# State-space stage: the skip term D x on GpSimd instead of TensorE

## The chip, the cores and the metric

The kernel runs on one core of a Trainium2 chip. TensorE multiplies matrices and writes to PSUM; VectorE, ScalarE and GpSimd work on tiles of 128 partitions in SBUF, the first two also in PSUM; SyncE issues most transfers. The engines run side by side, each through its own queue in order, and wait for one another on semaphores. The metric is the device time of one execution in microseconds, the median of several runs.

## The reference, cut to what matters

A model of six stages: expert layer, linear recurrence, expert layer, expert layer, state-space stage, expert layer, on x of 2 batches x 2048 tokens x 256 channels. The change lies in the state-space stage. Cut to it:

```python
x = xBC[..., :D_SSM]                       # after the causal convolution and silu; 8 heads of 64
dtp = jax.nn.softplus(dt + dt_bias)
xd = x4 * dtp[..., None]                   # x4: x split in heads
y = _ssd(xd, dA, Bm, Cm)                   # Y_diag (inside a chunk) + Y_off (from the chunks before)
y = y + D[None, None, :, None] * x4        # the skip term
t = y * jax.nn.silu(z)
yn = t * jax.lax.rsqrt(jnp.mean(t * t, axis=-1, keepdims=True) + EPS) * norm_w
return yn @ W_out.T
```

## The kernel before, in words

The stage (`ssd`) takes 128 tokens of each of the 2 batches in one step j, so that 16 steps run through the sequence; n = 2 j + b counts the tiles. Each engine has a hand-written order of work (`body`) which a loop repeats (`units`: two steps written out, a loop over pairs, the rest written out). Waits on semaphores are the only other order. Step j finishes chunk j and already projects, convolves and gates chunk j + 1.

Of one tile, in the order of data:

- TensorE transposes xs (x after convolution) into tok_ps and forms C B^T in gb_ps (`chunk_in`, L1552 to L1556). ScalarE copies both out, x_tok (L1317) and gb (L1321).
- TensorE in `skip_and_before`: xs times skip_diag, a diagonal matrix of D built once on GpSimd (L1157), into bank yd_ps, four float32 matmuls that open its accumulation (L1563); then C times the state into yo_ps (L1566).
- VectorE: xd = x_tok dt (`scale_in`, L1433, both inputs in SBUF), y = yo_ps from_start (`off_diagonal`, L1440, one input in PSUM).
- GpSimd in `to_state`: xdd = xd to_end (L1204), then the decay of the state (L1208). Then the inverse norm (`inverse_rms`, L1194, L1197), its share of the convolution of j + 1 (`convolve`, L1184 tap, L1188 sum), at the end of the step the pick of cumulative sums (L1169, L1171) and `carry` (L1178).
- TensorE in `decays` (L1574, L1578), ScalarE's exponentials (L1329, with minus_cs as the bias), VectorE's two scores = decay gb (`scores`, L1449, both inputs in SBUF), TensorE's `within` (L1588), which adds score xd to yd_ps, and `chunk_state` (L1596).
- VectorE in `gated`: y = yd_ps + y (L1463), state = yo_ps + state (L1466), u = y zs (L1471, both inputs in SBUF). Then ScalarE squares u (L1306), TensorE transposes and projects it, VectorE adds the result to x (`finish`, L1425).

Between these VectorE convolves five blocks of chunk j + 1 (L1409, three steps of 128 x 256 each, both inputs in SBUF): one block in the first half of the step, two ahead of the scores of batch 1, two behind them. At the end of the step it normalises the x of the next one (xn, L1389), which TensorE transposes (L1520).

Of the kernel before, what the change touches and what calls it, by code (L numbers as in the profile page):

```python
# [14 lines left out]
P = 128  # L15
# [997 lines left out]
def ssd(g, x, tiles, name, pending):  # L1013
# [16 lines left out]
    with ExitStack() as ctx:  # L1030
# [11 lines left out]
        dt_bias, a_log, d_skip = (st.sb(n, [P, H]) for n in ("dt_bias", "a_log", "d_skip"))  # L1042
        skip_diag = st.sb("skip_diag", [P, XB, P])
        tri = st.sb("tri", [P, P])
# [18 lines left out]
        zs = st.sb("zs", [P, 2, B, DI])  # L1063
        x_tok, xd, xdd, y, u = (st.sb(n, [P, B, DI]) for n in ("x_tok", "xd", "xdd", "y", "u"))
        gb = st.sb("gb", [P, B, 2 * P])
# [20 lines left out]
        xd_done, xdd_done, decayed = sem("xd_done"), sem("xdd_done"), sem("decayed")  # L1086
        score_done = sem("score_done")
        decay_put, decay_got = [sem(f"decay_put{q}") for q in range(2)], [sem(f"decay_got{q}") for q in range(2)]
# [57 lines left out]
        def _(pool):  # L1146
# [7 lines left out]
            pool.wait_ge(loaded, 16 * N_LOADED)  # L1154
            g.wait_constants(pool)
            for c in range(XB):
                nc.gpsimd.tensor_tensor(heads(skip_diag[:, c, :]), heads(g.ident[:]), d_skip[:, 2 * c:2 * c + 2]  # L1157
                                        .unsqueeze(2).broadcast_to([P, 2, HD]), ALU.mult)
            pool.wait_ge(w_hi, 1)
# [40 lines left out]
            def to_state(j, b):  # L1200
                n, t = j * B + b, tile_of(j, b)
                pool.wait_ge(xd_done, n + 1)
                at_least(pool, sum_put, n - 1)
                nc.gpsimd.tensor_tensor(heads(xdd[:, b, :]), heads(xd[:, b, :]), per_head(to_end, t),  # L1204
                                        ALU.mult).then_inc(xdd_done, 1)
                pool.wait_ge(before_put, n + 1)
                at_least(pool, state_done, n - 1)
                nc.gpsimd.tensor_tensor(heads(state[:, b, :]), heads(state[:, b, :]), per_head(chunk_decay, t),  # L1208
                                        ALU.mult).then_inc(decayed, 1)
# [20 lines left out]
        def _(act):  # L1230
# [82 lines left out]
            def chunk(j, b):  # L1313
                n = j * B + b
                act.wait_ge(tok_put, n + 1)
                at_least(act, xd_done, n - 1)
                nc.scalar.copy(x_tok[:, b, :], tok_ps[:]).then_inc(tok_got, 1)  # L1317
                act.wait_ge(gb_put, n + 1)
                at_least(act, score_done, (n - 1) * 2)
                at_least(act, sum_put, n - 1)  # L1320
                nc.scalar.copy(gb[:, b, :], gb_ps[:, 0:2 * P]).then_inc(gb_got, 1)  # L1321
# [41 lines left out]
        def _(dve):  # L1363
# [95 lines left out]
            def gated(j, par, b):  # L1459
                n = j * B + b  # L1460
                dve.wait_ge(within_put, n + 1)
                dve.wait_ge(off_done, n + 1)
                nc.vector.tensor_tensor(y[:, b, :], yd_ps[:], y[:, b, :], ALU.add).then_inc(y_done, 1)  # L1463
                dve.wait_ge(sum_put, n + 1)
                dve.wait_ge(decayed, n + 1)
                nc.vector.tensor_tensor(state[:, b, :], yo_ps[:], state[:, b, :], ALU.add).then_inc(state_done, 1)  # L1466
                dve.wait_ge(y_done, n + 1)
                dve.wait_ge(zs_done[b], j + 1)
                at_least(dve, sq_done, n - 1)
                at_least(dve, uT_put, n - 1)  # L1470
                nc.vector.tensor_tensor(u[:, b, :], y[:, b, :], zs[:, par, b, :], ALU.mult).then_inc(u_done, 1)  # L1471
# [34 lines left out]
        def _(pe):  # L1506
# [50 lines left out]

            def skip_and_before(j, b):

                n = j * B + b  # L1560
                at_least(pe, y_done, n)
                for c in range(XB):
                    nc.tensor.matmul(yd_ps[:, c * P:(c + 1) * P], xs[:, c, b, :], skip_diag[:, c, :], start=(c == 0),  # L1563
                                     stop=False, skip_group_check=True)
                at_least(pe, state_done, n)
                nc.tensor.matmul(yo_ps[:], xs[:, XB + 1, b, :], state[:, b, :], start=True, stop=True).then_inc(before_put, 1)  # L1566
# [15 lines left out]
            def within(j, b):  # L1582
                n = j * B + b
                pe.wait_ge(score_done, 2 * n + 2)
                pe.wait_ge(xd_done, n + 1)
                for h in range(H):
                    cols = slice(h * HD, (h + 1) * HD)
                    mm = nc.tensor.matmul(yd_ps[:, cols], score[:, b, h, :], xd[:, b, cols], start=False,  # L1588
                                          stop=(h == H - 1), skip_group_check=True)
                mm.then_inc(within_put, 1)  # L1590
# [34 lines left out]
            def body(j, par, first, last):  # L1625
# [6 lines left out]
                if not last:  # L1632
                    transpose_x(j + 1)
                skip_and_before(j, 0)
                pe.wait_ge(csT_got, j + 1)
# [10 lines left out]
                chunk_in(j, 1)  # L1646
                skip_and_before(j, 1)
                decays(j, 1)
# [1023 lines left out]
```

## Time and profile before

| | |
|---|---|
| time, median of 3 runs | 3163.07 us (3162.6 to 3170.5) |
| the profiled execution | 3172.31 us, span 3170.5 us |
| TensorE matmul, weight load | busy 79%, 66% |
| VectorE, ScalarE, GpSimd | busy 65%, 40%, 37% |
| loop of the stage | about 2477 to 2885 us, 16 steps |

Times in the trace count from the start of the span. PE is a matmul, PEld a weight load, DVE VectorE, ACT ScalarE, POOL GpSimd. A float32 matmul appears as two passes. The eight PSUM banks of the stage are all named s_ssd_bank, so lines tell them apart. The clock is that which the chip granted TensorE, as a share of its higher level of 2.4 GHz.

### The profile page before, as it was taken

To read this page: it belongs to the slowest core of one execution; us is meant where nothing else is said; L and a number is where in the kernel's file an instruction comes from. 1 tells how busy PE (TensorE), PEld (TensorE's weight loads), DVE (VectorE), ACT (ScalarE), POOL (GpSimd) and SP (SyncE) were. 2 spreads that over 40 slices of the span, in tenths; PEclk is the share of its full clock that TensorE was granted. 3 is DMA by queue.
4 is the path that set the end of the run, shared out by engine and by line. 5 is a ranking of instruction groups with operands and counts; after the bars stand their busy time and mean duration, and the time that the engine had idled before them with its cause. 6 is when DMAs were issued, how large, how long until landed. Compare 5 with 4: busy or idle time off the path is not lost. (4 is left out here: it accounts for less than half of the span.)

```text
span 3170.5 us, 97415 instructions
## 1 busy us (share of the span) xinstructions
PE 2491.7 (79%) x36800; PEld 2083.0 (66%) x36800; DVE 2056.6 (65%) x5137; ACT 1257.5 (40%) x3380; POOL 1165.7 (37%) x1283
## 2 busy tenths in 40 slices
PE   6769993577777778777695999318996899996999
PEld 6767772566656656666684877316775788885776
DVE  4576662777677677664458766447864677775776
ACT  3365552333333333331345555211112677774110
POOL 2215453545445445321220555565202455552000
PEclk9889996798998898987898999758995999997999
DMA  5114442100000000000220444422000000000000
GB/s 157 44 31 141 140 140 74 29 24 20 21 24 21 22 22 24 17 4 4 77 71 6 138 141 140 125 76 68 26 1 29 1 1 0 0 0 27 14 21 20
DMA packets 120872, 154.10 MB, mean 49 GB/s; under 512 B 20362, under 2 KB 102682, under 8 KB 120450
## 3 DMA queue, kind: packets, MB, share of 16 engines
q0 software_dynamic: 26016, 71.08, 8.0%
q1 hardware_dynamic: 94434, 77.07, 7.7%
q8 instruction: 304, 4.98, 0.7%
q14 instruction: 118, 0.97, 0.1%
HBM read 98.01 MB, written 50.07 MB: 47 GB/s over the span
## 5 line engine op out<-in xcount | busy, mean ns | idle before, releaser
L571 POOL DMA_INDIRECT s_ffn_xg<-xn_rows,s_ffn_row_index x286 | 270.7, 946 | 460.7 <-PE s_ffn_xT_ps L762 249.5
L2282 DVE STREAM_TRANSPOSE s_attn_S<-s_attn_o 128x128 f32<-128x128 f32 x256 | 79.2, 309 | 262.1 <-PE s_attn_o L2463 255.5
L2463 PE MATMUL s_attn_o<-s_attn_MQ,s_attn_S 32*32 32x40 f32 x8192 | 151.5, 210 | 99.7 <-issue 62.2
L410 PE MATMUL s_ffn_y_ps<-s_ffn_w_hi,s_ffn_xT_hi 128*128 128x512 f32 x512 | 217.7, 425 | 1.8 <-DVE s_ffn_odd L942 1.8
L196 PE MATMUL s_ffn_xT_ps<-ident,s_ffn_en_xn 128*128 128x128 f32 x256 | 59.8, 321 | 187.7 <-DVE s_ffn_en_xn L165 185.5
L410 PE MATMUL s_ffn_y_ps<-s_ffn_w_lo,s_ffn_xT_hi 128*128 128x512 f32 x512 | 205.3, 401 | 0.0
L410 PE MATMUL s_ffn_y_ps<-s_ffn_w_hi,s_ffn_xT_lo 128*128 128x512 f32 x512 | 205.2, 401 | 0.0
L688 DVE TENSOR_TENSOR s_ffn_exT_lo<-s_ffn_xT_ps,s_ffn_exT_hi 128x256 fp32r<-128x256 f32 x286 | 121.4, 424 | 121.8 <-ACT s_ffn_exT_hi L608 120.8
L2463 PEld LDWEIGHTS s_attn_o<-s_attn_MQ,s_attn_S 32*32 32x32 f32 x8192 | 126.2, 117 | 110.4 <-issue 108.6
L937 DVE SCALAR_TENSOR_TENSOR x<-s_ffn_y_ps,s_ffn_combine,x 128x256 f32<-128x256 f32 x256 | 123.3, 482 | 112.9 <-PE s_ffn_y_ps L410 65.7
L214 ACT COPY s_ffn_en_xT<-s_ffn_xT_ps 128x256 f32<-128x256 f32 x128 | 47.8, 374 | 353.3 <-PE s_ffn_xT_ps L196 353.2
L410 PE MATMUL s_ffn_gu_ps<-s_ffn_gu_hi,s_ffn_exT_hi 128*128 x572 | 186.2, 326 | 0.3 <-issue 0.3
L196 PEld LDWEIGHTS s_ffn_xT_ps<-ident,s_ffn_en_xn 128*128 128x128 f32 x256 | 34.3, 159 | 200.2 <-DVE s_ffn_en_xn L165 100.8
L410 PE MATMUL s_ffn_gu_ps<-s_ffn_gu_lo,s_ffn_exT_hi 128*128 x572 | 162.4, 284 | 0.0
L410 PE MATMUL s_ffn_gu_ps<-s_ffn_gu_hi,s_ffn_exT_lo 128*128 x572 | 162.1, 283 | 0.0
L1942 POOL DMA_INDIRECT s_attn_late_rows<-ys_rows,s_attn_late_index x128 | 126.3, 986 | 49.7 <-issue 36.7
L92 POOL DMA_INDIRECT s_ffn_late_rows<-ys_rows,slot_index x128 | 129.4, 1011 | 38.4 <-issue 37.9
L608 ACT CAST s_ffn_exT_hi<-s_ffn_xT_ps 128x256 fp32r<-128x256 f32 x286 | 107.5, 376 | 87.5 <-PE s_ffn_xT_ps L762 87.3
L2448 PE MATMUL s_attn_o<-s_attn_Gm,s_attn_v_rows 32*32 32x80 f32 x4096 | 115.1, 249 | 24.0 <-issue 15.3
L1409 DVE SCALAR_TENSOR_TENSOR s_ssd_conv<-s_ssd_xbc,s_ssd_conv_w,s_ssd_conv 128x256 f32<-128x256 f32 x240 | 120.2, 552 | 13.7 <-ACT s_ssd_conv L1276 12.6
L410 PEld LDWEIGHTS s_ffn_y_ps<-s_ffn_w_hi,s_ffn_xT_hi 128*128 128x128 f32 x512 | 97.9, 191 | 45.6 <-issue 23.0
L2448 PEld LDWEIGHTS s_attn_o<-s_attn_Gm,s_attn_v_rows 32*32 32x32 f32 x4096 | 85.6, 115 | 55.2 <-issue 46.4
(390 smaller groups left out, 8247.0 us busy)
## 6 DMA issues: line engine op xcount, KB each, us to landing
ys_rows<-s_ffn_ys SPq DMA_DIRECT2D x286, 128.0 KB, 1.7
xn_rows<-s_ffn_en_xn SPq DMA_DIRECT2D x64, 128.0 KB, 1.7
s_ffn_xg<-xn_rows,s_ffn_row_index POOLq DMA_INDIRECT x286, 2.8
x<-in_L_attn_x_dram SPq DMA_DIRECT2D x4, 1024.0 KB, 10.2
s_ffn_staged<-n_L_ffn_expert_gate_dram SPq DMA_DIRECT2D x16, 256.0 KB, 4.1
s_ffn_staged<-in_L_ffn_expert_up_dram SPq DMA_DIRECT2D x16, 256.0 KB, 4.2
s_ffn_staged<-n_L_ffn_expert_down_dram SPq DMA_DIRECT2D x8, 512.0 KB, 5.8
s_ffn_staged<-in_L_ffn_expert_w_dram SPq DMA_DIRECT2D x16, 256.0 KB, 4.7
```

Source lines behind the costliest of these rows:

```text
L92: self.nc.gpsimd.indirect_dma_start(self.rows[:, t % self.ring, r, :], None, self.pending.rows, bass.IndirectOffsetOnAxis(ap=self.pending. ...
L196: mm = nc.tensor.transpose(self.xT_ps[t % 2][:, k * P:(k + 1) * P], self.xn[:, t % self.RX, k * P:(k + 1) * P], g.ident[:])
L410: mm = nc.tensor.matmul(out, l, r, start=(start and n == 0), stop=(stop and n == 2))
L571: nc.gpsimd.indirect_dma_start(xg[:, i % XG, :], None, xn_rows, bass.IndirectOffsetOnAxis(ap=row_index[:, i:i + 1], axis=0)).then_inc(xg_l ...
L608: nc.scalar.copy(exT_hi[:, j % 2, :], xT_ps[j % 2][:, 0:D]).then_inc(e_xhi, 1)
L688: nc.vector.tensor_tensor(exT_lo[:, j % 2, :], xT_ps[j % 2][:, 0:D], exT_hi[:, j % 2, :].bitcast(F32), ALU.subtract).then_inc(e_xlo, 1)
L937: nc.vector.scalar_tensor_tensor(x[:, t, :], y, c, x[:, t, :], ALU.mult, ALU.add).then_inc(even_done, 1)
L1409: nc.vector.scalar_tensor_tensor(conv[:, c], xbc[:, c, :, k:k + P], conv_w[:, c, k:k + 1], conv[:, c], ALU.mult, ALU.add).then_inc(conv_do ...
L1942: nc.gpsimd.indirect_dma_start(late_rows[:, r % 2, b, :], None, pending.rows, bass.IndirectOffsetOnAxis(ap=late_index[:, b, r:r + 1], axis ...
L2282: nc.vector.transpose(S[:], src[:, :, half * STEP + HT:(half + 1) * STEP]).then_inc(S_done, 1)
L2448: mm = nc.tensor.matmul(o_ps[u % 2][h, bg * 2 * STEP:(bg + 1) * 2 * STEP], v_rows[h, par, bg * UT + u, :], Gm[h, u // 2 % 2, u % 2 * BG + ...
L2463: mm = nc.tensor.matmul(o_ps[u % 2][h, at:at + STEP], S[h, bg, :], MQ[h, u // 2 % 2, u % 2, bg, half * STEP:(half + 1) * STEP], start=Fals ...
```

## The change

skip_diag and its products go. A tile dx is added. GpSimd forms dx = x_tok D, waits for it, and once VectorE has written y = yo_ps from_start adds dx to y in place, between xdd and the state's decay; VectorE's second sum waits for this (skip_done) instead of for its own first. The matmuls of `within` now each start their own columns of yd_ps, and the wait until yd_ps is free moves ahead of them. ScalarE's copy of x_tok waits until the dx of two tiles ago has been formed.

```diff
             pool.wait_ge(loaded, 16 * N_LOADED)
-            g.wait_constants(pool)
-            for c in range(XB):
-                nc.gpsimd.tensor_tensor(heads(skip_diag[:, c, :]), heads(g.ident[:]), d_skip[:, 2 * c:2 * c + 2]
-                                        .unsqueeze(2).broadcast_to([P, 2, HD]), ALU.mult)
             pool.wait_ge(w_hi, 1)
...
                 nc.gpsimd.tensor_tensor(heads(xdd[:, b, :]), heads(xd[:, b, :]), per_head(to_end, t),
                                         ALU.mult).then_inc(xdd_done, 1)
-                pool.wait_ge(before_put, n + 1)
+                at_least(pool, skip_done, n - 1)
+                nc.gpsimd.tensor_tensor(heads(dx[:, b, :]), heads(x_tok[:, b, :]),
+                                        d_skip[:].unsqueeze(2).broadcast_to([P, H, HD]), ALU.mult).then_inc(dx_done, 1)
+                pool.wait_ge(dx_done, n + 1)
+                pool.wait_ge(off_done, n + 1)
+                nc.gpsimd.tensor_tensor(y[:, b, :], y[:, b, :], dx[:, b, :], ALU.add).then_inc(skip_done, 1)
                 at_least(pool, state_done, n - 1)
...
                 at_least(act, xd_done, n - 1)
+                at_least(act, dx_done, n - 1)
                 nc.scalar.copy(x_tok[:, b, :], tok_ps[:]).then_inc(tok_got, 1)
...
                 dve.wait_ge(within_put, n + 1)
-                dve.wait_ge(off_done, n + 1)
+                dve.wait_ge(skip_done, n + 1)
                 nc.vector.tensor_tensor(y[:, b, :], yd_ps[:], y[:, b, :], ALU.add).then_inc(y_done, 1)
...
-            def skip_and_before(j, b):
-
+            def before(j, b):
                 n = j * B + b
-                at_least(pe, y_done, n)
-                for c in range(XB):
-                    nc.tensor.matmul(yd_ps[:, c * P:(c + 1) * P], xs[:, c, b, :], skip_diag[:, c, :], start=(c == 0),
-                                     stop=False, skip_group_check=True)
                 at_least(pe, state_done, n)
...
                 pe.wait_ge(xd_done, n + 1)
+                at_least(pe, y_done, n)
                 for h in range(H):
                     cols = slice(h * HD, (h + 1) * HD)
-                    mm = nc.tensor.matmul(yd_ps[:, cols], score[:, b, h, :], xd[:, b, cols], start=False,
-                                          stop=(h == H - 1), skip_group_check=True)
+                    mm = nc.tensor.matmul(yd_ps[:, cols], score[:, b, h, :], xd[:, b, cols], start=True, stop=True)
                 mm.then_inc(within_put, 1)
```

## Rows read from the trace of the kernel before

**Rows 1.** Page, busy us, share of the span and instructions of each engine.

```profile
PE 2491.7 (79%) x36800; PEld 2083.0 (66%) x36800; DVE 2056.6 (65%) x5137; ACT 1257.5 (40%) x3380; POOL 1165.7 (37%) x1283
```

**Rows 2.** Windows: stretch, length, busy us by engine, granted clock, DMA share, GB/s.

```profile
2502.00:2857.00 355.00, 353.29 (x2394) 291.82 (x2392) 268.49 (x484) 253.71 (x636) 189.17 (x259) 1.00 0.00 0
```

**Rows 3.** Waits, 2502 to 2857 us: who for whom, total us, times, longest.

```profile
POOL s_ssd_xdd L1204 <- DVE s_ssd_xd L1433: 69.3, 16, 5.1
```

**Rows 4.** Timeline of weight loads, one step: start, us, operation, [idle before, releaser].

```profile
2632.47 0.97 PEld L1563 LDWEIGHTS s_ssd_bank<-s_ssd_skip_diag,s_ssd_xs 128*128 128x128 f32 x8
2633.36 0.30 PEld L1566 LDWEIGHTS s_ssd_bank<-s_ssd_state,s_ssd_xs 128*128 128x128 f32 x2
...
2639.74 1.86 PEld L1588 LDWEIGHTS s_ssd_bank<-s_ssd_xd,s_ssd_score 128*128 128x128 f32 x16 [0.30 <-DVE s_ssd_score L1449]
...
2653.03 1.99 PEld L1588 LDWEIGHTS s_ssd_bank<-s_ssd_xd,s_ssd_score 128*128 128x128 f32 x16
```

**Rows 5.** Timeline of VectorE, the same step.

```profile
2629.01 0.69 DVE L1463 TENSOR_TENSOR s_ssd_y<-s_ssd_bank,s_ssd_y 128x512 f32<-128x512 f32 x1 [0.20 <-PE s_ssd_bank L1588]
...
2633.41 0.69 DVE L1433 TENSOR_TENSOR s_ssd_xd<-s_ssd_x_tok,s_ssd_dt 128x512 f32<-128x512 f32 x1 [1.15 <-ACT s_ssd_x_tok L1317]
...
2638.02 0.69 DVE L1449 TENSOR_TENSOR s_ssd_score<-s_ssd_decay,s_ssd_gb 128x512 f32<-128x512 f32 x1 [2.11 <-issue]
2639.00 0.69 DVE L1449 TENSOR_TENSOR s_ssd_score<-s_ssd_decay,s_ssd_gb 128x512 f32<-128x512 f32 x1 [0.28 <-ACT s_ssd_decay L1329]
...
2643.44 0.68 DVE L1471 TENSOR_TENSOR s_ssd_u<-s_ssd_y,s_ssd_zs 128x512 f32<-128x512 f32 x1
...
2645.51 0.69 DVE L1433 TENSOR_TENSOR s_ssd_xd<-s_ssd_x_tok,s_ssd_dt 128x512 f32<-128x512 f32 x1 [0.77 <-ACT s_ssd_x_tok L1317]
2646.74 0.69 DVE L1440 TENSOR_TENSOR s_ssd_y<-s_ssd_bank,s_ssd_from_start 128x512 f32<-128x512 f32 x1 [0.54 <-PE s_ssd_bank L1566]
2647.35 3.49 DVE L1409 SCALAR_TENSOR_TENSOR s_ssd_conv<-s_ssd_xbc,s_ssd_conv_w,s_ssd_conv 128x256 f32<-128x256 f32 x6
2650.76 1.28 DVE L1449 TENSOR_TENSOR s_ssd_score<-s_ssd_decay,s_ssd_gb 128x512 f32<-128x512 f32 x2
...
2652.56 2.46 DVE L1409 SCALAR_TENSOR_TENSOR s_ssd_conv<-s_ssd_xbc,s_ssd_conv_w,s_ssd_conv 128x256 f32<-128x256 f32 x6
2655.20 0.69 DVE L1463 TENSOR_TENSOR s_ssd_y<-s_ssd_bank,s_ssd_y 128x512 f32<-128x512 f32 x1 [0.18 <-PE s_ssd_bank L1588]
```

**Rows 6.** Line L1409 in 2640.6 to 2642.3 and 2647.3 to 2650.9: ns min/median/max.

```profile
L1409 DVE SCALAR_TENSOR_TENSOR s_ssd_conv<-s_ssd_xbc,s_ssd_conv_w,s_ssd_conv x3: 483/485/581, 2640.7 to 2641.8; 128x256 f32<-128x256 f32 x3
...
L1409 DVE SCALAR_TENSOR_TENSOR s_ssd_conv<-s_ssd_xbc,s_ssd_conv_w,s_ssd_conv x6: 471/476/1259, 2647.3 to 2650.4; 128x256 f32<-128x256 f32 x6
```

**Rows 7.** Timeline of GpSimd, the same step.

```profile
2634.36 1.04 POOL L1204 TENSOR_TENSOR s_ssd_xdd<-s_ssd_xd,s_ssd_to_end 128x512 f32<-128x512 f32 x1 [5.06 <-DVE s_ssd_xd L1433]
...
2640.88 1.10 POOL L1184 TENSOR_SCALAR s_ssd_tap<-s_ssd_xbc,s_ssd_conv_w 128x256 f32<-128x256 f32 x1 [3.56 <-ACT s_ssd_conv L1276]
...
2643.98 0.73 POOL L1188 TENSOR_TENSOR s_ssd_conv<-s_ssd_conv,s_ssd_tap 128x256 f32<-128x256 f32 x1 [0.16 <-POOL s_ssd_tap L1184]
...
2645.78 1.01 POOL L1188 TENSOR_TENSOR s_ssd_conv<-s_ssd_conv,s_ssd_tap 128x256 f32<-128x256 f32 x1 [0.16 <-POOL s_ssd_tap L1184]
...
2647.75 1.22 POOL L1208 TENSOR_TENSOR s_ssd_state<-s_ssd_state,s_ssd_chunk_decay 128x512 f32<-128x512 f32 x1
```

**Rows 8.** Timeline of the first step, GpSimd and VectorE.

```profile
2487.30 0.73 POOL L1188 TENSOR_TENSOR s_ssd_conv<-s_ssd_conv,s_ssd_tap 128x256 f32<-128x256 f32 x1
...
2487.42 1.15 DVE L1471 TENSOR_TENSOR s_ssd_u<-s_ssd_y,s_ssd_zs 128x512 f32<-128x512 f32 x1
```

**Rows 9.** GpSimd by line and shape: count | busy us, mean ns | idle before, releaser.

```profile
L1204 POOL TENSOR_TENSOR s_ssd_xdd<-s_ssd_xd,s_ssd_to_end 128x512 f32<-128x512 f32 x32 | 33.3, 1041 | 86.8 <-DVE s_ssd_xd L1433 86.8
...
L1160 POOL TENSOR_TENSOR s_ssd_wz_lo<-s_ssd_w_in,s_ssd_wz_hi 128x1024 fp32r<-128x1024 f32 x1 | 2.3, 2341 | 10.7 <-ACT s_ssd_wo_hi L1243 10.7
...
L1875 POOL TENSOR_TENSOR s_attn_wo_lo<-s_attn_A_inst,s_attn_wo_hi 128x512 fp32r<-128x512 f32 x1 | 1.3, 1262 | 0.0
```

More of the change, by code:

```diff
@@ L1042, in ssd @@
         dt_bias, a_log, d_skip = (st.sb(n, [P, H]) for n in ("dt_bias", "a_log", "d_skip"))
-        skip_diag = st.sb("skip_diag", [P, XB, P])
         tri = st.sb("tri", [P, P])
@@ L1063, in ssd @@
         zs = st.sb("zs", [P, 2, B, DI])
-        x_tok, xd, xdd, y, u = (st.sb(n, [P, B, DI]) for n in ("x_tok", "xd", "xdd", "y", "u"))
+        x_tok, xd, xdd, dx, y, u = (st.sb(n, [P, B, DI]) for n in ("x_tok", "xd", "xdd", "dx", "y", "u"))
         gb = st.sb("gb", [P, B, 2 * P])
@@ L1086, in ssd @@
         xd_done, xdd_done, decayed = sem("xd_done"), sem("xdd_done"), sem("decayed")
-        score_done = sem("score_done")
+        score_done, dx_done, skip_done = sem("score_done"), sem("dx_done"), sem("skip_done")
         decay_put, decay_got = [sem(f"decay_put{q}") for q in range(2)], [sem(f"decay_got{q}") for q in range(2)]
@@ L1633, in body @@
                     transpose_x(j + 1)
-                skip_and_before(j, 0)
+                before(j, 0)
                 pe.wait_ge(csT_got, j + 1)
@@ L1646, in body @@
                 chunk_in(j, 1)
-                skip_and_before(j, 1)
+                before(j, 1)
                 decays(j, 1)
```

## The prediction

> **What bounds the kernel now.** Read the page's head first: TensorE is busy for 79% of the span, VectorE for 65%, GpSimd for 37% [rows 1]. These are means over six stages. The change lies in one, whose steady part runs from about 2502 to 2857 us. There TensorE is busy for 353.3 of 355 us at a granted clock of 1.00, VectorE for 268.5, GpSimd for 189.2 [rows 2]. So TensorE looks like the bound, and GpSimd like an engine with room. The waits say the same: GpSimd idles 69.3 us ahead of xdd alone, for VectorE [rows 3], and TensorE's wait for VectorE's scores is 0.30 us a step [rows 4]. Before believing it, ask what GpSimd's work does to VectorE.
>
> One step of the loop lasts 26.19 us: the sum y of batch 1 starts at 2629.01 and again at 2655.20 [rows 5]. There are 16. Times below are those of this step.
>
> **What is removed.** Eight weight loads per batch (four float32 matmuls of two passes). In batch 0 they begin at 2632.47 and the next matmul's load at 2633.36, so they take 0.89 us of TensorE's queue [rows 4]; in batch 1 the same eight take 0.89 again. That is 1.78 us a step, 28.5 us in 16 steps. The four products that build skip_diag ahead of the loop are worth nothing: behind them GpSimd sits idle for 10.7 us until ScalarE's casts are done [rows 9].
>
> **What is added.** On GpSimd, per batch: dx = x_tok times a per-head factor, a wait for itself, and y + dx. The first has the form of xdd (1.04 us). The second, two plain 512-wide tiles, is not in this stage. Its nearest row is a plain 512-wide difference elsewhere, 1.26 us; the lower end is the per-head form, 1.04 [rows 9]. I take 1.26, the row it is nearest to: both read two plain tiles, and a plain 256-wide sum already needs 0.73 [rows 7]. GpSimd's wait for itself costs 0.16 us between a tap and its sum [rows 7], 0.17 with rounding. Behind these are queued, on GpSimd, the state's decay, the inverse norm, the convolution (first batch only) or the pick of cs (second), and for these wait VectorE's state sum, its finish, and TensorE's transpose. By place alone all this is hidden: GpSimd sits idle 3.56 us before its convolution [rows 7], and VectorE's sum y of batch 1 comes at 2655.20 [rows 5], 7 us after GpSimd's xdd. The new wait of ScalarE (dx_done) is for the batch two earlier, and TensorE's moved wait (y_done) was met long before: nothing for either.
>
> **What GpSimd does to VectorE.** This is the term that decides. Six convolution steps of VectorE take 2.46 us when GpSimd is idle and 3.49 when it runs xdd and the state's decay [rows 5]. It isn't a general slowing: among the six in 2647.3 to 2650.4 the median is 476 ns and one took 1259 [rows 6]. That one ended at 2649.25, 0.28 us after GpSimd's product (2647.75 + 1.22) [rows 6, 7]. A 512-wide product of VectorE, u, that met GpSimd's sum in the first step took 1.15 instead of 0.68 us and ended 0.54 after it [rows 8]. The other way round, GpSimd's sum of 2645.78 took 1.01 instead of 0.73, as VectorE's xd ran until 2646.20 [rows 5, 7]: it began 0.14 before that end. VectorE's sums with one operand in PSUM keep their 0.69 beside GpSimd (2646.74) [rows 5]. So an instruction of VectorE with both inputs in SBUF and one of GpSimd shut each other out, and where both queue they alternate: xdd, one step, decay, one step.
>
> The Trainium skill, "SBUF — State Buffer", section "Who interferes with whom", states this as a rule against the change: a VectorE instruction with two SBUF inputs contends with a GpSimd one that reads SBUF, and the later of the two is fully blocked. The 1259 ns row agrees. For GpSimd's one-input tap it does not: beside a tap of 1.10 us the longest of three steps took 581 ns [rows 6, 7]. Nothing of the sum below hangs on the taps.
>
> **Batch 0 by this rule.** xd ends at 2634.10; GpSimd runs xdd from 2634.36, dx until 2636.41, waits 0.17, sums until 2637.84. VectorE's first score is now at 2638.02; with the matmuls gone it is due up to 0.89 sooner, near 2637.5, inside that sum. It ends 0.55 after it, 2638.39; the decay slips in 0.14 before that and ends at 2639.29; the second score ends 0.55 later, 2639.84. Before, it ended at 2639.69 (2639.00 + 0.69) [rows 5]. TensorE's within waits for just this score already [rows 4], so the 0.89 is lost whole and 0.15 more.
>
> **Batch 1.** Carry the 0.15, of which xd keeps 0.10: it ends at 2646.30 (2645.51 + 0.69 + 0.10), and GpSimd's convolution at 2646.89 (2645.78 + 1.01 + 0.10). VectorE's first of six steps is let in there and ends at 2647.17; xdd follows (2647.03 to 2648.07); then step 2 to 2648.35, dx to 2649.25, step 3 to 2649.53, the sum 2649.42 to 2650.68, step 4 to 2650.96, decay to 2651.86, step 5 to 2652.14. Each step was 0.40 apart; here each waits for a whole instruction of GpSimd. Step 6, then two scores 0.6 apart: the last ends at 2653.74. Now it ends at 2652.04 and TensorE begins within at 2653.03 [rows 4, 5], so a slack of about 1.0 becomes a wait, and within begins 0.75 late (0.04 for the signal). Behind the scores come u's low part (0.60) and six steps of 0.40, and y of batch 1 starts at 2656.63, 1.4 late. Counted from TensorE, itself 0.75 late, that is 0.7, and after VectorE's 0.22 and 0.18 us of waits there are used up, TensorE's transposes of the next step come some 0.35 late: the first score is then due 0.54 sooner than now instead of 0.89, which is the 2637.5 above.
>
> **Sum.** +0.75 us a step, in the 15 steps that convolve: +11.3. The last step's scores come about 0.2 sooner: nothing. The span of the profiled execution, 3170.5 us, would be 3182; its own time is 3172.31, 9.2 above the median of the three (3163.07). I add the difference to the median: 3163.1 + 11.3 = **3174 us**. With the sum at 1.04 us, 0.22 less in each batch, the step grows by 0.3: 3168.
>
> The Trainium skill, "GPSIMD Engine Reference", section 3.1, gives 2.6 cycles an element for two inputs at 1.2 GHz: 1.11 us for 512, an estimate. By it the step grows by about 0.45 us, and the time is about 3170. The rows of 1.04 and 1.26 lie on both sides of it.
>
> **Rivals.**
> TensorE stays the bound (faster). If VectorE's blocked steps fit into its idle time, the 28.5 us are gained: 3135. For it: TensorE is busy 99.5% of the stretch, and VectorE has 86 us idle in it [rows 2]. Against it: that idle time lies in batch 0, and batch 1 has none from 2646.74 until y, 0.2 us apart [rows 5].
> The second batch is hit harder (slower still). GpSimd's second convolution sum and VectorE's u start 0.54 us apart now, u first (2643.44 and 2643.98) [rows 5, 7]. After the change GpSimd's first tap comes about 0.3 sooner, as TensorE's channels do, and u 0.1 later, as within does: 0.1 us apart or less. If GpSimd's comes first, u ends 0.66 late, and with it ScalarE's square and x_tok, xd and the chain of batch 1: +1.5 a step, 3163 + 22 = 3185. The first step shows that order, u 1.15 us [rows 8]; the later ones don't (0.68) [rows 5]. It decides as soon as the two have changed places.
> A wash (no change). The sum costs 1.04, or VectorE wins a turn more per batch: a step between -0.6 and +0.6 us, 3154 to 3172, most likely 3167.
> That the change doesn't do what it says can be left out: the matmuls are gone from the diff.
>
> **Numbers.** A measurement tells 0.3%, 9.5 us, from no change. Chances: forecast 0.42 (its own range 3169 to 3180), harder hit 0.18, wash 0.28, TensorE the bound 0.12. Of the forecast's, 0.08 lies under 3172.6. So slower 0.34 + 0.18 = 0.52, same 0.28 + 0.08 = 0.36, faster 0.12. The range leaves out the 0.12 below and some 0.08 above: 3155 to 3189.
>
> **What the profile after would show.** Right: the scores of batch 0 near 0.9 and 1.4 us instead of 0.69, four of the six steps of batch 1 near 1.2 us, GpSimd's new sum at 1.26, TensorE waiting about 1 us and 1.5 us for the scores ahead of within, a step of 26.9 us. Wrong: steps that keep 476 ns beside GpSimd's new instructions, or a step near 24.4 us with TensorE busy throughout. If the granted clock fell below 1.00 in the loop, TensorE's new waits would cost more than this.

## The result and the profile after

The kernel takes 3184.58 us now (median of 7 runs, 3181.38 to 3206.19) against 3163.07 (7 runs, 3159.43 to 3170.5): ratio 1.008, 95% interval 1.006 to 1.0099. It is slower, by 21.5 us; the forecast was 11.3. The profiled execution took 3203.72 us, span 3201.9, one of the longer of its runs. Its first u comes 10.7 us later than that of before (2498.16 and 2487.42). Of this, 7.2 us lie ahead of the stage, where the change does nothing (first xn at 2466.6 and 2459.4). The other 3.6 lie in the stage's lead-in, from the first xn to the first u: there the granted clock fell to 0.50 in the trace of after (2487 to 2491) and stayed at 1.00 from 2469 on in the trace of before. Over the eleven traces of this text the lead-in takes 27.2 to 33.0 us, and 27.5 in experiment 6, which has the change's work too, so it is not shown that the change causes this. The loop behind it is compared by itself.

The page's first part, after; beside [rows 1] GpSimd has 81 us more, VectorE 45, and TensorE 5 us more with 256 matmuls fewer.

```profile
PE 2497.0 (78%) x36544; PEld 2076.1 (65%) x36544; DVE 2101.2 (66%) x5137; ACT 1259.2 (39%) x3380; POOL 1246.9 (39%) x1343
```

Windows of the kernel after: some of the 15 stretches from batch 0's u to the next one, called steps from here on, and the sum of all 15. Columns as in [rows 2].

```profile
2498.16:2527.14 28.98, 26.56 (x150) 21.00 (x149) 22.79 (x37) 18.80 (x47) 17.25 (x22) 0.88 0.00 1
...
2582.38:2609.28 26.90, 24.75 (x162) 19.64 (x161) 22.85 (x37) 18.89 (x47) 18.96 (x24) 1.00 0.00 1
2609.28:2637.72 28.44, 26.17 (x162) 20.73 (x161) 23.21 (x37) 18.88 (x47) 18.98 (x24) 0.94 0.00 0
...
2882.22:2911.60 29.38, 25.43 (x132) 19.41 (x131) 20.14 (x31) 15.96 (x40) 16.32 (x21) 0.83 0.00 1
sum 413.44, PE 379.29 PEld 300.00 DVE 342.09 ACT 280.56 POOL 280.30; mean PE 25.29 PEld 20.00 DVE 22.81 ACT 18.70 POOL 18.69
```

The same view of the kernel before: an ordinary step, the last one and the sum.

```profile
2617.25:2643.44 26.19, 26.05 (x178) 21.52 (x177) 19.78 (x38) 18.77 (x47) 13.78 (x20) 1.00 0.00 0
...
2852.40:2878.59 26.19, 24.66 (x147) 19.56 (x146) 17.89 (x32) 15.84 (x40) 11.53 (x16) 0.91 0.00 1
sum 391.17, PE 387.76 PEld 319.18 DVE 295.91 ACT 279.18 POOL 205.12; mean PE 25.85 PEld 21.28 DVE 19.73 ACT 18.61 POOL 13.67
```

The 15 steps took 413.44 us instead of 391.17: +22.3, from one trace of each kernel; the medians differ by 21.5. The steps at clock 1.00 last about 26.9 us. But four steps in the middle (clock 0.94) last 28.4 to 28.5, the first 28.98 and the last 29.38. The forecast's sum had not priced these. TensorE, 26.05 us busy in a step of before, is busy for 24.75 and idle for 2.15.

Timeline of VectorE, after, one step at clock 1.00 (beside [rows 5]).

```profile
2582.38 0.68 DVE L1472 TENSOR_TENSOR s_ssd_u<-s_ssd_y,s_ssd_zs 128x512 f32<-128x512 f32 x1
...
2585.64 5.95 DVE L1410 SCALAR_TENSOR_TENSOR s_ssd_conv<-s_ssd_xbc,s_ssd_conv_w,s_ssd_conv 128x256 f32<-128x256 f32 x6
2591.52 1.28 DVE L1450 TENSOR_TENSOR s_ssd_score<-s_ssd_decay,s_ssd_gb 128x512 f32<-128x512 f32 x2
...
2603.32 2.35 DVE L1450 TENSOR_TENSOR s_ssd_score<-s_ssd_decay,s_ssd_gb 128x512 f32<-128x512 f32 x2 [2.11 <-issue]
```

By line, these six convolution steps and the two scores of batch 0 (ns min/median/max).

```profile
L1410 DVE SCALAR_TENSOR_TENSOR s_ssd_conv<-s_ssd_xbc,s_ssd_conv_w,s_ssd_conv x6: 474/1263/1511, 2585.6 to 2591.1; 128x256 f32<-128x256 f32 x6
...
L1450 DVE TENSOR_TENSOR s_ssd_score<-s_ssd_decay,s_ssd_gb x2: 900/1140/1380, 2603.3 to 2604.3; 128x512 f32<-128x512 f32 x2
```

Timeline of GpSimd, the same step (beside [rows 7]).

```profile
2582.55 1.10 POOL L1183 TENSOR_TENSOR s_ssd_conv<-s_ssd_conv,s_ssd_tap 128x256 f32<-128x256 f32 x1 [0.16 <-POOL s_ssd_tap L1179]
...
2587.98 1.35 POOL L1206 TENSOR_TENSOR s_ssd_y<-s_ssd_y,s_ssd_dx 128x512 f32<-128x512 f32 x1
2589.30 1.22 POOL L1208 TENSOR_TENSOR s_ssd_state<-s_ssd_state,s_ssd_chunk_decay 128x512 f32<-128x512 f32 x1
...
2602.38 1.29 POOL L1206 TENSOR_TENSOR s_ssd_y<-s_ssd_y,s_ssd_dx 128x512 f32<-128x512 f32 x1
```

Timeline of weight loads, this step and the next: within in batch 1, in batch 0, and in batch 1 again (beside [rows 4]).

```profile
2592.85 1.86 PEld L1585 LDWEIGHTS s_ssd_bank<-s_ssd_xd,s_ssd_score 128*128 128x128 f32 x16 [1.69 <-DVE s_ssd_score L1450]
...
2605.72 1.86 PEld L1585 LDWEIGHTS s_ssd_bank<-s_ssd_xd,s_ssd_score 128*128 128x128 f32 x16 [0.98 <-DVE s_ssd_score L1450]
...
2619.77 2.23 PEld L1585 LDWEIGHTS s_ssd_bank<-s_ssd_xd,s_ssd_score 128*128 128x128 f32 x16 [1.70 <-DVE s_ssd_score L1450]
```

Read them together. In batch 1 the six steps need 5.95 us instead of 3.49: four of them each wait for one instruction of GpSimd. In batch 0 the first score meets the new sum and the second the decay: 2.35 us for both. TensorE, which waited 0.30 us a step for the scores, waits 0.98 us in batch 0 and 1.69 in batch 1. All this is a step of 26.9 us. The third load row is the beginning of a 28.44 us step. Windows of the kernel after, around it:

```profile
2619.00:2621.00 2.00, 1.23 (x11) 1.23 (x12) 2.00 (x5) 1.77 (x5) 1.02 (x4) 1.00 0.00 0
2621.00:2623.00 2.00, 2.00 (x9) 1.48 (x9) 2.00 (x6) 0.67 (x2) 0.04 (x1) 0.55 0.00 0
2623.00:2625.00 2.00, 2.00 (x10) 1.49 (x8) 1.25 (x3) 0.24 (x1) 0.18 (x1) 0.60 0.00 0
2625.00:2627.00 2.00, 2.00 (x20) 1.98 (x19) 1.39 (x4) 0.99 (x4) 0.00 (x0) 1.00 0.00 0
```

TensorE waits 1.70 us until 2619.77; then its granted clock is 0.55 and 0.60, mostly the lower level of 1.2 GHz, and 1.00 again from 2625. The step is 1.54 us longer than the one before it.

### The profile page after: what moved, and what is told of

It is laid out like the page before. It is cut to its first block and busy times, and to the rows that moved or that the text cites. A ratio compares the mean times of both kernels' runs of the same rounds, so it can differ in the third digit from the quotient of the medians.

```text
span 3201.9 us, 96965 instructions
## 1 busy us (share of the span) xinstructions
PE 2497.0 (78%) x36544; PEld 2076.1 (65%) x36544; DVE 2101.2 (66%) x5137; ACT 1259.2 (39%) x3380; POOL 1246.9 (39%) x1343
## 5 line engine op out<-in xcount | busy, mean ns | idle before, releaser
L1410 DVE SCALAR_TENSOR_TENSOR s_ssd_conv<-s_ssd_xbc,s_ssd_conv_w,s_ssd_conv 128x256 f32<-128x256 f32 x240 | 156.2, 702 | 8.4 <-ACT s_ssd_conv L1276 7.3
```

The lines of the kernel that those rows point to most:

```text
L1410: nc.vector.scalar_tensor_tensor(conv[:, c], xbc[:, c, :, k:k + P], conv_w[:, c, k:k + 1], conv[:, c], ALU.mult, ALU.add).then_inc(conv_do ...
```

## The experiments

Three questions. Is it GpSimd's reading beside VectorE that makes the step longer, or the new wait, or the longer queue on GpSimd? Where does the removed TensorE work go? And is the rest of the loss the clock? Each experiment stands with an ordinary step in the windows view used above; the sums of its 15 steps, from the same view, stand in a table at the end.

**1. The skip term left out altogether.**

```diff
-                at_least(pool, skip_done, n - 1)
-                nc.gpsimd.tensor_tensor(heads(dx[:, b, :]), heads(x_tok[:, b, :]),
-                                        d_skip[:].unsqueeze(2).broadcast_to([P, H, HD]), ALU.mult).then_inc(dx_done, 1)
-                pool.wait_ge(dx_done, n + 1)
                 pool.wait_ge(off_done, n + 1)
-                nc.gpsimd.tensor_tensor(y[:, b, :], y[:, b, :], dx[:, b, :], ALU.add).then_inc(skip_done, 1)
...
-                at_least(act, dx_done, n - 1)
...
-                dve.wait_ge(skip_done, n + 1)
+                dve.wait_ge(off_done, n + 1)
```

> The skip term is left out of the computation: neither TensorE's products nor GpSimd's two instructions. Theory (GpSimd's two instructions shut VectorE out and eat the gain): without them TensorE bounds the step again, which falls from 26.18 to about 24.4 us (2 x 0.89 less), the granted clock stays at 1.00 in the loop, and the time is about 3163 - 28 = 3135 us. Rival (the removed products lie beside other work, and their removal gains nothing by itself): about 3163 us.

Windows:

```profile
2577.29:2601.85 24.56, 24.41 (x162) 19.70 (x161) 20.07 (x38) 18.80 (x47) 13.82 (x20) 1.00 0.00 0
```

Measured: 3140.34 us, ratio 0.9939 [0.9919, 0.9959]. A step is 1.63 us shorter than before, of 1.78 that leave TensorE's queue, and TensorE is busy throughout. So TensorE was the bound, and the removed matmuls are worth nearly all they cost. The work that the change puts on GpSimd takes back 2.3 us a step (26.90 against 24.56).

**2. GpSimd only writes.** Two fills of the length of dx and of the sum, with the same waits for dx and for VectorE's first sum; the skip term is missing from the result.

```diff
-                nc.gpsimd.tensor_tensor(heads(dx[:, b, :]), heads(x_tok[:, b, :]),
-                                        d_skip[:].unsqueeze(2).broadcast_to([P, H, HD]), ALU.mult).then_inc(dx_done, 1)
+                nc.gpsimd.memset(dx[:, 0:1130], 0.0).then_inc(dx_done, 1)
...
-                nc.gpsimd.tensor_tensor(y[:, b, :], y[:, b, :], dx[:, b, :], ALU.add).then_inc(skip_done, 1)
+                nc.gpsimd.memset(dx[:, 0:1400], 0.0).then_inc(skip_done, 1)
```

> The skip term is left out; GpSimd fills a spare tile twice instead (1130 and 1400 columns, sized for 1.04 and 1.26 us by the fills of 1024 columns in 0.95 and 80 in 0.16), with the same waits, and VectorE waits for the second fill as it does for the sum. GpSimd is as long busy as in the changed kernel but reads nothing. Theory (VectorE is shut out where both read SBUF): the convolution steps beside the fills keep 0.47 us, the step is near 24.4 us, the time near 3135 to 3140 us. Rival 1 (GpSimd's longer queue, or the new wait of VectorE for it, costs the time): as the changed kernel, about 3185 us. Rival 2 (any GpSimd instruction shuts VectorE out): the same, and the convolution steps near 1.2 us.

Windows:

```profile
2573.72:2598.66 24.94, 24.24 (x162) 19.71 (x161) 20.26 (x38) 18.77 (x47) 18.74 (x24) 1.00 0.00 0
```

By line, the six convolution steps beside xdd and both fills:

```profile
L1409 DVE SCALAR_TENSOR_TENSOR s_ssd_conv<-s_ssd_xbc,s_ssd_conv_w,s_ssd_conv x6: 470/472/1351, 2577.0 to 2579.9; 128x256 f32<-128x256 f32 x6
```

Timelines of the same step: the two fills of batch 1, the decay of batch 0, and VectorE's second score beside it:

```profile
2578.02 1.03 POOL L1202 MEMSET s_ssd_dx<- 128x1130 f32 x1
2579.30 1.27 POOL L1205 MEMSET s_ssd_dx<- 128x1400 f32 x1 [0.25 <-POOL s_ssd_dx L1202]
...
2593.46 1.04 POOL L1207 TENSOR_TENSOR s_ssd_state<-s_ssd_state,s_ssd_chunk_decay 128x512 f32<-128x512 f32 x1
```

```profile
2593.79 1.25 DVE L1449 TENSOR_TENSOR s_ssd_score<-s_ssd_decay,s_ssd_gb 128x512 f32<-128x512 f32 x1 [0.28 <-ACT s_ssd_decay L1329]
```

Measured: 3145.38 us, ratio 0.9948 [0.9931, 0.9965]. GpSimd is as busy as in the kernel after (18.74 us a step against 18.96), its queue as long and the wait for it the same, yet only one of the six steps is blocked, by xdd. The step is 1.96 us shorter than after's 26.90. So the length of GpSimd's queue and its waits are worth some 0.4 us (24.94 against 24.56), and what sets the change's two instructions apart from fills is worth 1.96. Even the 0.4 goes with a blocked score: the fills push the decay of batch 0 to 2593.46, beside the second score, which takes 1.25 us, and TensorE waits 0.87 us for it (0.31 in experiment 1). The Trainium skill, "SBUF — State Buffer", section "Who interferes with whom", says that a VectorE instruction with two SBUF inputs contends with a GpSimd one that reads SBUF and not with one that only writes; the row of 472 ns agrees.

**3. The same work without VectorE's wait.** GpSimd's sum goes to a spare tile and reads x_tok and dx, so the skip term is missing from the result.

```diff
-                nc.gpsimd.tensor_tensor(y[:, b, :], y[:, b, :], dx[:, b, :], ALU.add).then_inc(skip_done, 1)
+                nc.gpsimd.tensor_tensor(spare[:, b, :], x_tok[:, b, :], dx[:, b, :], ALU.add).then_inc(skip_done, 1)
...
-                at_least(act, dx_done, n - 1)
+                at_least(act, skip_done, n - 1)
...
-                dve.wait_ge(skip_done, n + 1)
+                dve.wait_ge(off_done, n + 1)
```

> GpSimd does the same two instructions, but its sum (x_tok + dx) goes to a spare tile, and VectorE's sum waits for its own first sum as before the change; the skip term is so left out of the result. Theory (shared reads, not the new wait): as the changed kernel, 3180 to 3190 us, four of six steps of batch 1 near 1.2 us. Rival (the wait for skip_done is what costs): near 3135 us.

Windows:

```profile
2569.13:2596.01 26.88, 24.73 (x162) 19.61 (x161) 22.82 (x37) 18.91 (x47) 18.95 (x24) 1.00 0.00 1
2596.01:2624.47 28.46, 26.16 (x162) 20.73 (x161) 23.20 (x38) 18.91 (x47) 19.00 (x24) 0.94 0.00 0
...
sum 413.48, PE 379.25 PEld 299.88 DVE 341.96 ACT 280.89 POOL 280.41; mean PE 25.28 PEld 19.99 DVE 22.80 ACT 18.73 POOL 18.69
```

Measured: 3181.99 us, ratio 1.0055 [1.0035, 1.0076]. The sum of the steps is that of the kernel after within 0.04 us, and the clock falls in as many steps (0.94 in four of them, 0.88 in the first, 0.83 in the last). The new wait costs nothing that this trace shows.

**4. GpSimd's work added, TensorE's kept.** The kernel before, with dx and a sum into spare tiles; only ScalarE's copy of two tiles later waits for them.

```diff
-                pool.wait_ge(before_put, n + 1)
+                at_least(pool, skip_done, n - 1)
+                nc.gpsimd.tensor_tensor(heads(dx[:, b, :]), heads(x_tok[:, b, :]),
+                                        d_skip[:].unsqueeze(2).broadcast_to([P, H, HD]), ALU.mult).then_inc(dx_done, 1)
+                pool.wait_ge(dx_done, n + 1)
+                pool.wait_ge(off_done, n + 1)
+                nc.gpsimd.tensor_tensor(spare[:, b, :], x_tok[:, b, :], dx[:, b, :], ALU.add).then_inc(skip_done, 1)
...
+                at_least(act, skip_done, n - 1)
```

> The kernel before, TensorE's products in place, with GpSimd's two instructions added into spare tiles that nobody but ScalarE's copy of two tiles later waits for. Theory: nothing is taken from TensorE, so the cost of the shut-out alone shows: batch 0's scores end about 0.3 us later than before, batch 1's about 1.9 us later against a slack of 1.0, the step grows from 26.18 to about 27.2 us and the time to about 3163 + 15 = 3178 us. As TensorE waits less than in the changed kernel, its granted clock stays at 1.00 in the loop. Rival (GpSimd has room, 37% busy): 3163 us.

Windows:

```profile
2567.81:2595.05 27.24, 26.52 (x178) 21.41 (x177) 21.70 (x37) 18.91 (x47) 18.53 (x24) 1.00 0.00 0
```

Measured: 3185.04 us, ratio 1.0067 [1.0047, 1.0087]. The added work alone costs 1.05 us a step. Beside it, taking the 1.78 us off TensorE is worth 0.34 (27.24 to 26.90), where alone it was worth 1.63: the rest turns into waiting for scores. The step is as expected, the time 7 us longer than expected: no step between the first and the last falls below clock 1.00, but these two do (0.94 and 0.90) and grow by 3.1 and 2.8 us.

**5. TensorE kept busy where it would wait.** The kernel after, with four constant float32 products of the size of those removed, ahead of the wait for the scores. They do nothing for the result, since within starts its columns anew.

```diff
             def within(j, b):
                 n = j * B + b
+                at_least(pe, y_done, n)
+                for c in range(XB):
+                    nc.tensor.matmul(yd_ps[:, c * P:(c + 1) * P], w_out[:, c, 0:P], g.ident[:], start=True, stop=True)
                 pe.wait_ge(score_done, 2 * n + 2)
                 pe.wait_ge(xd_done, n + 1)
-                at_least(pe, y_done, n)
```

> The changed kernel with four float32 products of constant tiles ahead of TensorE's wait for the scores, into the bank that within then overwrites: about 0.9 us of TensorE's queue per batch, as much as the change took away, but placed where TensorE waits about 1.0 and 1.7 us. Theory (beside the shut-out, the changed kernel loses time in steps whose granted clock falls below 1.00 after TensorE's wait: 28.4 instead of 26.87 us in about one step of three, and the first and last): with TensorE busy in its waits every step of the loop is at 1.00 and 26.8 to 26.9 us, and the time is 3170 to 3176 us. Rival (the clock has another cause, or the products push TensorE itself): 3182 us or more, clock 0.94 in some steps.

Windows, then in a second fence the weight loads of within in batch 1:

```profile
2596.64:2623.50 26.86, 26.36 (x178) 21.60 (x177) 22.77 (x37) 18.96 (x47) 19.00 (x24) 1.00 0.00 0
...
2865.24:2890.49 25.25, 23.02 (x150) 18.32 (x149) 19.92 (x32) 15.98 (x40) 15.85 (x20) 1.00 0.00 1
sum 400.71, PE 390.87 PEld 319.08 DVE 339.86 ACT 281.22 POOL 281.02; mean PE 26.06 PEld 21.27 DVE 22.66 ACT 18.75 POOL 18.73
```

```profile
2580.23 1.86 PEld L1587 LDWEIGHTS s_ssd_bank<-s_ssd_xd,s_ssd_score 128*128 128x128 f32 x16 [0.56 <-DVE s_ssd_score L1450]
```

Measured: 3177.18 us, ratio 1.002 [1.0007, 1.0034]. More work on TensorE, and the loop is 12.7 us shorter than after's. The time lies a microsecond above the expected range. The ordinary step is the same (26.86); but every step stands at clock 1.00, the last too. So of after's +22.3 us in the loop 12.7 are the clock, and 9.5 are left for the blocked VectorE (400.71 less 391.17). The 9.5 are the low side of that share: the last step is 0.94 us shorter than that of before, which stood at clock 0.91 itself, and the 14 steps ahead of it are 10.5 us longer than in the kernel before.

**6. Batch 0's decay moved behind both scores.** The kernel after, with the decay of batch 0 behind both scores, to spare the second one.

```diff
+                if b == 0:
+                    pool.wait_ge(score_done, 2 * n + 2)
                 at_least(pool, state_done, n - 1)
```

> The changed kernel, but in batch 0 GpSimd decays the state only after both scores. Theory (the second score of batch 0 is shut out by the decay, 1.38 us instead of 0.69): it falls back to 0.69, within of batch 0 begins some 0.8 us sooner; GpSimd's convolution starts 0.3 to 0.5 later and takes part of that back in batch 1. Step 26.2 to 26.5 us, time 3168 to 3178 us, with clock falls as in the changed kernel. Rival (batch 1 alone sets the step, batch 0's gain is lost there): step 26.85 us, time 3184 us.

Sum of the windows, and the timelines of VectorE, GpSimd and the weight loads in one step:

```profile
sum 445.77, PE 405.54 PEld 323.43 DVE 348.67 ACT 280.29 POOL 280.70; mean PE 27.04 PEld 21.56 DVE 23.24 ACT 18.69 POOL 18.71
```

```profile
2602.67 1.15 DVE L1474 TENSOR_TENSOR s_ssd_u<-s_ssd_y,s_ssd_zs 128x512 f32<-128x512 f32 x1
...
2602.53 0.75 POOL L1183 TENSOR_TENSOR s_ssd_conv<-s_ssd_conv,s_ssd_tap 128x256 f32<-128x256 f32 x1 [0.17 <-POOL s_ssd_tap L1179]
...
2614.24 3.35 PEld L1587 LDWEIGHTS s_ssd_bank<-s_ssd_xd,s_ssd_score 128*128 128x128 f32 x16 [2.80 <-DVE s_ssd_score L1452]
```

Measured: 3224.0 us, ratio 1.0166 [1.0148, 1.0184]: the expectation missed by far. GpSimd's convolution comes later, so that its first sum meets u and not its second; it starts 0.14 us ahead of u, and u takes 1.15 us instead of 0.68. The rest of the convolution, and xdd, dx, the sum and the decay with it, moves into batch 1's convolution steps. TensorE waits 2.80 us for the scores of batch 1, and the loads of within stretch from 1.86 to 3.35 us: the granted clock is 0.89 or 0.94 in 14 of the 15 steps and 0.83 in the last. It is the mechanism of the rival "harder hit", by another sum, and with the clock it costs 54.6 us.

**7 and 8. Batch 0's skip term on GpSimd, batch 1's on TensorE.** Experiment 7 has the change's order; 8 has dx and the sum ahead of xdd, and xdd and the decay behind both scores. The diff is that of 8 against the kernel before.

```diff
                 pool.wait_ge(xd_done, n + 1)
+                if b == 0:
+                    at_least(pool, skip_done, j)
+                    nc.gpsimd.tensor_tensor(heads(dx[:]), heads(x_tok[:, b, :]),
+                                            d_skip[:].unsqueeze(2).broadcast_to([P, H, HD]), ALU.mult).then_inc(dx_done, 1)
+                    pool.wait_ge(dx_done, j + 1)
+                    pool.wait_ge(off_done, n + 1)
+                    nc.gpsimd.tensor_tensor(y[:, b, :], y[:, b, :], dx[:], ALU.add).then_inc(skip_done, 1)
+                    pool.wait_ge(score_done, 2 * n + 2)
                 at_least(pool, sum_put, n - 1)
...
-                for c in range(XB):
-                    nc.tensor.matmul(yd_ps[:, c * P:(c + 1) * P], xs[:, c, b, :], skip_diag[:, c, :], start=(c == 0),
-                                     stop=False, skip_group_check=True)
+                if b == 1:
+                    for c in range(XB):
+                        nc.tensor.matmul(yd_ps[:, c * P:(c + 1) * P], xs[:, c, b, :], skip_diag[:, c, :], start=(c == 0),
+                                         stop=False, skip_group_check=True)
...
```

> Batch 0's skip term on GpSimd as in the change, batch 1's on TensorE as before. Theory: in batch 0 the scores end as late as before (the decay shuts out the second one), so TensorE's 0.89 us is lost there; batch 1 has only the shut-outs it had. Step 26.0 to 26.4 us against 26.18, time 3160 to 3167 us, clock 1.00 in the loop. Rival (the shut-out is a matter of GpSimd's load as a whole): step 26.5 us, about 3168.

> As the kernel before it (batch 0 on GpSimd, batch 1 on TensorE), but GpSimd forms dx and the sum first and xdd and the decay only behind both scores of batch 0. Between xd and the scores VectorE has only sums with one operand in PSUM, so theory says nothing is shut out there: the scores keep 0.69 us and come 0.89 us sooner. GpSimd's convolution starts some 0.5 us later against TensorE, which batch 1 has slack for in part. Step 25.3 to 25.8 us, time 3150 to 3157 us, faster than both kernels. Rival (GpSimd's later chain takes it back in batch 1): step 26.2 us, 3163.

Experiment 7, windows, and timeline of VectorE's scores of batch 0:

```profile
2588.43:2614.60 26.17, 25.16 (x170) 20.63 (x169) 20.76 (x37) 18.78 (x47) 17.23 (x22) 1.00 0.00 0
```

```profile
2608.45 2.54 DVE L1459 TENSOR_TENSOR s_ssd_score<-s_ssd_decay,s_ssd_gb 128x512 f32<-128x512 f32 x2 [1.91 <-issue]
```

Experiment 8, windows, timeline of VectorE's scores of batch 1 and the second score of batch 0, and by line the convolution steps that follow the latter:

```profile
2595.41:2621.36 25.95, 25.71 (x171) 20.60 (x170) 21.44 (x37) 18.96 (x47) 16.56 (x22) 1.00 0.00 0
```

```profile
2602.57 2.13 DVE L1460 TENSOR_TENSOR s_ssd_score<-s_ssd_decay,s_ssd_gb 128x512 f32<-128x512 f32 x2
...
2616.19 0.69 DVE L1460 TENSOR_TENSOR s_ssd_score<-s_ssd_decay,s_ssd_gb 128x512 f32<-128x512 f32 x1 [0.28 <-ACT s_ssd_decay L1340]
```

```profile
L1420 DVE SCALAR_TENSOR_TENSOR s_ssd_conv<-s_ssd_xbc,s_ssd_conv_w,s_ssd_conv x3: 485/648/1148, 2617.9 to 2619.8; 128x256 f32<-128x256 f32 x3
```

Measured: 3175.02 us, ratio 1.0016 [1.0003, 1.0029], and 3165.58, ratio 0.9991 [0.9975, 1.0006]. In experiment 7 the step is the expected one, 26.17 us: the scores of batch 0 take 2.54 us, and the 0.89 of TensorE is lost. The expected clock was missed: five steps between the first and the last stand at 0.93 to 0.98, the last at 0.87. In 8 the scores are free again (0.69), but xdd and the decay meet the convolution steps that come behind (1148 ns). GpSimd's convolution is later behind them, and so are xdd and the decay of batch 1: they meet its scores (2.13 us for both instead of 1.28), for which TensorE waits 0.46 us. The step gains a quarter of a microsecond, less than the 0.4 to 0.9 expected, and the times show no difference. Here the move of GpSimd's work only moved what it shuts out.

**9. Only the decay behind the scores.** As 8, with xdd ahead of them again; the diff is against 8.

```diff
                     nc.gpsimd.tensor_tensor(y[:, b, :], y[:, b, :], dx[:], ALU.add).then_inc(skip_done, 1)
-                    pool.wait_ge(score_done, 2 * n + 2)
                 at_least(pool, sum_put, n - 1)
...
+                if b == 0:
+                    pool.wait_ge(score_done, 2 * n + 2)
                 pool.wait_ge(before_put, n + 1)
```

> As the split of the run before (batch 0's skip term on GpSimd, batch 1's on TensorE; dx and the sum first), but xdd goes in front of the scores again and only the state's decay stands behind them. Theory (an instruction of GpSimd costs only where a VectorE instruction with two SBUF inputs is due): in batch 0 dx, the sum and xdd end near 2637.9 on the scale of the step shown, so the first score ends 0.55 later, 2638.4, the second follows in 0.69, near 2639.1 instead of 2639.69; GpSimd's convolution comes only one decay (1.2 us) behind the second score and ends by about its old place. A step near 25.6 us (26.19 before), 16 steps -9 us: 3150 to 3158, and TensorE at clock 1.00 in the loop. Rival (any work of GpSimd moved behind the scores costs VectorE's convolution later what it saves): a step of 25.9 us or longer, 3160 to 3168, as the run before.

Windows, then timelines: VectorE's u, xd and the scores of batch 0, and GpSimd's dx and xdd ahead of them:

```profile
2580.36:2605.92 25.56, 25.36 (x171) 20.55 (x170) 21.04 (x37) 18.91 (x47) 16.21 (x22) 1.00 0.00 0
```

```profile
2580.36 1.15 DVE L1486 TENSOR_TENSOR s_ssd_u<-s_ssd_y,s_ssd_zs 128x512 f32<-128x512 f32 x1
...
2596.53 0.69 DVE L1445 TENSOR_TENSOR s_ssd_xd<-s_ssd_x_tok,s_ssd_dt 128x512 f32<-128x512 f32 x1 [0.64 <-ACT s_ssd_x_tok L1329]
...
2600.60 0.69 DVE L1461 TENSOR_TENSOR s_ssd_score<-s_ssd_decay,s_ssd_gb 128x512 f32<-128x512 f32 x1 [2.11 <-issue]
2601.58 0.69 DVE L1461 TENSOR_TENSOR s_ssd_score<-s_ssd_decay,s_ssd_gb 128x512 f32<-128x512 f32 x1 [0.29 <-ACT s_ssd_decay L1341]
...
2597.30 1.04 POOL L1206 TENSOR_TENSOR s_ssd_dx<-s_ssd_x_tok,s_ssd_d_skip 128x512 f32<-128x512 f32 x1 [3.76 <-DVE s_ssd_xd L1445]
...
2599.66 1.04 POOL L1212 TENSOR_TENSOR s_ssd_xdd<-s_ssd_xd,s_ssd_to_end 128x512 f32<-128x512 f32 x1
```

Measured: 3154.24 us, ratio 0.9962 [0.9946, 0.9978]. The expected step of 25.6 us is there, though not in the expected way: both scores keep 0.69 us. GpSimd starts sooner behind xd (0.08 us after its end, 2597.22; 0.26 in the kernel before), and the first score starts 3.38 us after that end, 0.54 sooner than in the kernel before (3.92; experiment 8 had expected 0.89), so xdd is all but done when the score begins. u takes 1.15 us here as in experiment 6, but TensorE does not wait for the scores of batch 1 behind it, and is busy for 25.36 of 25.56 us. It is the shortest of the kernels that compute everything: its median is 15.1 us under that of the kernel before in the same series (3169.35), of which the loop accounts for 8.4.

The sums of the 15 steps against the medians. Each is set against before: the sum against 391.17, the median against the median of before measured with it (3163.07 for after, 3164.18 for experiments 1 to 4, 3169.70 for 5 to 8, 3169.35 for 9).

| kernel | 15 steps, us | difference | difference of medians, us |
|---|---|---|---|
| after | 413.44 | +22.3 | +21.5 |
| 1 without the skip term | 367.20 | -24.0 | -23.8 |
| 2 writes only | 373.13 | -18.0 | -18.8 |
| 3 no wait | 413.48 | +22.3 | +17.8 |
| 4 both | 410.75 | +19.6 | +20.9 |
| 5 TensorE kept busy | 400.71 | +9.5 | +7.5 |
| 6 late decay | 445.77 | +54.6 | +54.3 |
| 7 batch 0 | 396.69 | +5.5 | +5.3 |
| 8 batch 0, late | 386.05 | -5.1 | -4.1 |
| 9 batch 0, decay late | 382.74 | -8.4 | -15.1 |

The loop accounts for the differences within 7 us. Each sum is that of one trace, and what lies around the loop varies by more from trace to trace: the stage begins at 2446.5 to 2466.6 us.

## Why the prediction was right, and which of its terms was not

- **What bounds the kernel.** Right. TensorE was the bound, and what left it was worth 1.63 us a step by itself (experiment 1), near the 1.78 of the sum. GpSimd's idle time was no room for work of this kind (1.05 us a step, experiment 4); for fills of the same length it nearly was (0.4 us, experiment 2).
- **The cost of the added work.** Right. dx takes 1.04 us at the least, as xdd does, and the sum 1.26 undisturbed: the row below has minimum, median and maximum of all 32, and the median is 0.09 us over the size taken. By place alone neither the queue nor the new wait would have cost much (0.4 us and nothing).

The tile's view, after:

```profile
L1206 POOL TENSOR_TENSOR s_ssd_y<-s_ssd_y,s_ssd_dx x32: 1264/1349/1693, 2487.8 to 2916.6; 128x512 f32<-128x512 f32 x32
```

- **The deciding term**, that two-input VectorE instructions and GpSimd's shut each other out and alternate: right, and shown by experiment 2, which takes away the reading, and the arithmetic with it, and keeps length, place and waits. Batch 0: scores of 0.90 and 1.38 us were forecast as 0.9 and 1.4, TensorE's wait of 0.98 as about 1. Batch 1: four of six steps between 1.26 and 1.51 us, forecast about 1.2; the wait of 1.69 was put at about 1.5.
- **The step**: 26.9 us, as forecast (26.94). The step's +0.7 us follows from the rule alone. Its parts fit less well, and that they add up to the forecast is in part luck: from within of batch 0 to that of batch 1 the step grew by 0.74 us (13.29 in the kernel before, 14.03 after), forecast 0.60, and from there to the next by -0.03 (12.90 and 12.87), forecast 0.15. So in batch 0 the removed 0.89 us are lost, as forecast, and no more, and the step grows in batch 1 alone.
- **The term that was mis-sized: what TensorE's new waits cost.** The sum counted them by their length and left the clock at 1.00; the last part named a fall as something that would cost more, without a price. They cost 12.7 us by experiment 5: four ordinary steps of about 1.5 us each, the first and the last step. So the blocked VectorE is 9.5 us of the loop's +22.3, near the 11.3 of the sum, and the clock the rest. That is why the measured time lies 10.6 us above the forecast: beyond the likeliest case's own range (3169 to 3180), inside the whole one, whose upper part was there for the rival "harder hit". That rival did not happen, so it is luck that the time lies inside. The forecast of the last step ("nothing") failed by the same: 29.38 us against 26.19, and 25.25 with TensorE kept busy. The trace of before had a row to price it from. In its last step TensorE waits 1.72 us ahead of within, about what the forecast gave it in every step of batch 1; from 2874 to 2878 the granted clock is 0.50, and the loads take 2.81 us instead of 1.86:

```profile
2873.12 2.81 PEld L1588 LDWEIGHTS s_ssd_bank<-s_ssd_xd,s_ssd_score 128*128 128x128 f32 x16 [1.72 <-DVE s_ssd_score L1449]
```

- **The rivals.** "Harder hit" forecast 3185, which is the time measured, but not what happened: u kept its 0.68 us, 0.17 ahead of GpSimd's second sum, as the order before had it. How near it was, experiment 6 shows, where a sum of GpSimd starts 0.14 us ahead of u. "TensorE stays the bound" is out: it is idle 2.15 us in an ordinary step. "A wash" is out by the interval.
- **Left open.** Which steps lose the clock. The waits of 1.69 us at 2592.85 and of 1.70 us at 2619.77 are alike, yet the clock fell behind the second alone. In experiment 7 it fell behind shorter ones, of 1.17 us until 2557.01 and of 1.27 us until 2689.71 (0.50 at 2560 to 2562 and at 2692 to 2694). So the length of the wait alone does not tell. A fill also does no arithmetic, and no run here tells that from the reading. Also not tried is a version that keeps GpSimd's reads away from VectorE in batch 1.

## What to carry to other kernels

Idle time on GpSimd is not by itself room for work with two inputs in SBUF: look in VectorE's timeline for instructions with two SBUF inputs in the place where the new work would land, and count one of them blocked for each instruction of GpSimd. Where such work takes load off TensorE, price the waits that it gives TensorE at the lower clock as well, from a step of the trace where the clock is already down (here the last step of before, 0.91, behind a wait of 1.72 us). If the move is still wanted, place GpSimd's instructions where VectorE reads PSUM or waits, as in experiment 9, and move no instruction to a place where it meets the next two-input work of VectorE, as in experiment 8.

## What the runs showed of the hardware that was not expected

- More work made the kernel faster: four products without use, in TensorE's waits, took 12.7 us off the loop (413.44 to 400.71), because the granted clock stayed at 1.00.
- Order within 0.2 us decides. GpSimd's 256-wide sum 0.17 us behind the start of u left u at 0.68 us; 0.14 us ahead of it made it 1.15.
- GpSimd's fills of 1.03 and 1.27 us left VectorE's two-input steps beside them at a median of 472 ns (of six, one took 1351 ns, beside xdd); with a product and a sum of nearly the same length in their place four of six took 1.26 to 1.51 us.
